# Two-layer graph network on one core: the zero-plane wait, the late-store wait and the last tile's product are moved

## Chip, cores and metric

The kernel runs on one core of one Trainium2 chip. The metric is the device time of one execution in microseconds, taken as the median of several runs. The engines are TensorE (PE), VectorE (DVE), ScalarE (ACT), GpSimd (POOL) and SyncE (SP). SP, ACT and POOL also issue the transfers.

## What is computed

There are N = 6250 nodes with 256 features and E = 206250 edges, sorted by destination. The first layer is a weighted neighbour sum with two dense products; the second is an equivariant message pass with 64 channels, a scalar and a three-vector each.

```python
h = relu(layernorm(x))
x = x + h @ W_self + segment_sum((h @ W_neighbor)[src] * edge_weight, dst) + bias
h = relu(layernorm(x))
up0, up1 = h0 @ W_up0, einsum(h1, W_up1)
tpw = mlp(edge_attr_16) @ M4              # 3 silu layers, 4 x 64 weights per edge
m0e = tpw[0]*x0*sh0 + tpw[3]*(x1 . sh1)/sqrt(3)     # x0, x1 = up0[src], up1[src]
m1e = tpw[1]*x0*sh1 + tpw[2]*x1*sh0
msg0, msg1 = segment_sum(m0e, dst), segment_sum(m1e, dst)
... node products of msg, a norm over all nodes, added to x
```

## The kernel before

The program is a row of blocks; between two blocks all engines meet at a barrier. The edges are cut into 202 units of 1024. Each engine runs its own hand-written order, and semaphores join them.

**First layer's edge block** (to about 1680 us). POOL gathers rows of `h` by indirect transfers (L611), PE sums them by destination with one-hot matrices (`sums`, L796), DVE adds the sums to `acc` (`add`, L937). Beside this run the edge network of the second layer (its results go to `r_tab`, 180 units) and the nodes' own product in 49 tiles: `tile_a` transposes a tile on PE (L827), DVE copies it (`tile_ht_copy`, L1008), `tile_b` multiplies it by W_self (L834), DVE adds it to x and the bias (`tile_out`, L1018), and ACT stores the result (`store_tile`, L679). At the end stand `LEFT` = 4 units with the last four tiles; for each, PE runs the sums of the first half (j = 0), `tile_a`, the sums of the second half (j = 1), and `tile_b`. Each of SP, ACT, PE and DVE counts up `settled1` when its part is over; ACT does so after the last tile's store has landed. POOL waits for all four, resets its queue, and the barrier follows.

**Node block** (1680 to 1773 us): the neighbour product, the second layer's layer norm, and the table `up_tab`.

**Second layer's edge block** (1773 to 3848 us). SP first loads two blocks of `h2t_tab` that a later block needs (`load_h2`, L1125, 400 KB each). Then `load_units` loads for each unit the indices (`in_src`, L1146), destinations and attributes (L1150) and radial rows (L1153) into two slots `s`. A load of indices waits until the gathers of the unit two before it have landed (L1145). POOL issues 8 gathers for each unit (L1181) as soon as the unit's indices are there and the products of the unit two before it are done. ACT scales the gathered rows (L1481), DVE forms the products (L1578 to L1587), PE makes the radial weights (L1513) and the sums by destination (L1526 to L1529), and DVE adds them to `acc` (L1598 to L1602).

Ahead of this, ACT fills plane 2 of `acc` with zeros (L1464), then the first 512 columns of plane 3 (L1465, which counts up `q_zero`). Those 512 columns hold `attr_l` and `r_l` of the late units: the 22 units whose radial rows the first layer did not make are made here, a quarter unit in each of the first `LR` = 90 rounds (a round is two units). `load_late` (L1140) loads a quarter's attributes into 32 rows of `attr_l`, PE runs three layers on it (`late_steps`, L1537), ACT applies silu and stores the quarter in `r_late` (`late_silu`, L1489 and L1491), which counts up `q_stored` by 16. The store of round k holds quarter k - 2. From round 90 on, the radial rows of a unit are read from `r_late` (`late_rows`).

SP waits for `q_zero` between `load_h2` and `load_units` (in the trace this wait stands on L454, where SP's next instruction is), and for all 90 stores between the two loops of `load_units` (L1163).

Of the kernel before, what the change touches and what calls it, by code (L numbers as in the profile page):

```python
# [23 lines left out]
NU = -(-E // (2 * SC))  # L24
# [3 lines left out]
ROUNDS = NU // 2  # L28
# [14 lines left out]
LEFT = NU - NPER * U - OFF  # L43
NR = NPER * VU + LEFT
LATE = NU - NR
LR = NR // 2
# [48 lines left out]
def build(nc, x, src, dst, attr16, attr4, weight, rec, w_self, w_nb, bias, w_up0, w_up1, m1, m2, m3, m4,  # L95
# [31 lines left out]
    with ExitStack() as ctx:  # L127
# [328 lines left out]
        s_turn = sem("s_turn")  # L456
# [81 lines left out]
        with nc.Block() as block:  # L538
# [214 lines left out]
            def _(pe):  # L753
# [31 lines left out]
                def sums(use, k9, i, j, part=(0, G)):  # L785

                    s = i % 2
                    if part[0] == 0:
                        pe.wait_ge(got1[s][j], k9 * (16 * G) + 16 * G)
                        if j == 0:  # L790
                            pe.wait_ge(hot1[s], use + 1)
                            pe.wait_ge(added1[s], use)
                    for g in range(*part):
                        q = j * G + g
                        for half in range(2):
                            mm = nc.tensor.matmul(sums_ps[s][:, half * WU:(half + 1) * WU], rows_1[:, s, q, half * P:(half + 1) * P],  # L796
                                                  hot_u[:, s, q, :], start=(q == 0 and half == 0), stop=(q == 7 and half == 1))
                    if part[1] == G:
                        mm.then_inc(summed1[s][j], 1)
# [22 lines left out]
                def tile_a(s, half, turn, n=P):  # L822

                    pe.wait_ge(tile_in[s], (pz * ((NTR + 1 - s) // 2) + half) * 32 + 32)
                    pe.wait_ge(tile_x1, turn)
                    for b in range(2):
                        mm = nc.tensor.transpose(tile_ps[:, b * P:b * P + n], ht_in[s][0:n, b * P:(b + 1) * P], ident[0:n, 0:n])  # L827
                    mm.then_inc(tile_tp, 1)
# [13 lines left out]
                with pe.Fori(0, passes(pe, 0)) as pz:  # L842
                    pe.wait_ge(fresh1, pz)
                    pe.sem_inc(s_turn, 1)
                    first(0, pz * (NR // 2), pz * NR)
                    group(pz * NG)
                    pe.wait_ge(r1_ready, pz * NR + 1)
                    first(1, pz * (NR // 2), pz * NR)
                    second(pz * NR)
                    pe.wait_ge(group_cols, pz * NG + 1)  # L850
                    tile_a(0, 0, pz * NTR)
                    pe.wait_ge(r1_ready, pz * NR + 2)
                    tile_b(pz * NTR)
                    with pe.Fori(0, NPER) as k:
                        for i in range(U):
                            use = pz * R1 + k * UP + i // 2
                            k9 = k * UP + i // 2
                            spot = SPOTS[BUILDS[i]]
                            c = B_SUM[i]
                            tile = pz * NTR + k * len(TILED) + (TILED.index(i) + 1 if i in TILED else 0)  # L860
                            for j in range(2):
                                m = V_SUM[i] + j
                                if j < STEPS[i]:
                                    step_a(k, m)
                                for _ in range(spot[2 * j]):
                                    chunk(k, c)
                                    c += 1
                                sums(use, k9, i, j, (0, G // 2))
                                if j < STEPS[i]:
                                    step_b(k, m)  # L870
                                sums(use, k9, i, j, (G // 2, G))
                                if j == 0 and i in TILED:
                                    if TILED.index(i) == 0:
                                        pe.wait_ge(group_cols, pz * NG + k + 1)
                                    n = TILED.index(i) + 1
                                    tile_a(n % 2, k * (len(TILED) // 2) + n // 2, tile)
                                if j == 0 and HIS[i]:
                                    dense(k, i)
                                if j == 0 and i == S_FROM + 2:
                                    pe.wait_ge(tile_x1, pz * NTR + k * len(TILED) + (len(TILED) + 1))  # L880
                                    group(pz * NG + k + 1)
                                for _ in range(spot[2 * j + 1]):
                                    chunk(k, c)
                                    c += 1
                            if i in TILED:
                                tile_b(tile)
                    for e in range(LEFT):
                        use, k9 = pz * R1 + (NPER * UP + e // 2), NPER * UP + e // 2
                        tile = pz * NTR + (NTR - LEFT + e)
                        if e < 2:  # L890
                            step_a(NPER, e)
                        elif e == 2:
                            pe.wait_ge(r2_ready, pz * NR + (NR - 1))
                            second(pz * NR + (NR - 1))
                        if e < 2:
                            step_b(NPER, e)
                        else:
                            pe.wait_ge(r3_ready, pz * NR + (NR - LEFT + e))
                            third(e % 2, pz * NR + (NR - LEFT + e))
                        sums(use, k9, e, 0)  # L900
                        if e == 0:
                            pe.wait_ge(group_cols, pz * NG + NG)
                        n = P if e < LEFT - 1 else NLAST
                        tile_a((NTR - LEFT + e) % 2, (NTR - LEFT + e) // 2, tile, n)
                        sums(use, k9, e, 1)
                        tile_b(tile, n)
                    pe.sem_inc(settled1, 1)

            @block.vector
# [225 lines left out]
        def load_units(sp, S, edge_views, rads, edge_used):  # L1135

            def load_late(pz, k):

                sp.wait_ge(q_z, pz * LR + k)
                sp.dma_start(attr_l[0:P // 4, :], attr_q[ds(NR * 4 + k, 1), :, :].rearrange("o p n -> (o p) n")).then_inc(q_attr, 16)  # L1140

            def load(u, pz, k, s, late=False):
                use = pz * ROUNDS + k
                for j in range(2):
                    sp.wait_ge(S["got"][s][j], k * (16 * G))  # L1145
                sp.dma_start(idx[:, s, :].rearrange("p (j g) -> p j g", g=G), unit_of(src_u, u)).then_inc(S["idx"][s], 16)  # L1146
                for used in edge_used:
                    sp.wait_ge(used[s], use)
                for to, view in edge_views:
                    sp.dma_start(to[:, s, :].rearrange("p (j g) -> p j g", j=2), unit_of(view, u)).then_inc(S["edge"][s], 16)  # L1150
                sp.wait_ge(S["rad_used"][s], use)
                for to, of in rads(u, s, late):
                    sp.dma_start(to, of).then_inc(S["rad"][s], 16)  # L1153

            with sp.Fori(0, passes(sp, 1)) as pz:
                sp.wait_ge(S["fresh"], pz)
                sp.sem_inc(s_turn, 1)
                with sp.Fori(0, LR) as k:
                    for s in range(2):
                        load(k * 2 + s, pz, k, s)  # L1160
                    load_late(pz, k)
                sp.wait_ge(q_stored, pz * (16 * LR) + 16 * LR)
                sp.sem_inc(s_turn, 1)  # L1163
                with sp.Fori(LR, ROUNDS) as k:
                    for s in range(2):
                        load(k * 2 + s, pz, k, s, late=True)
                sp.sem_inc(S["settled"], 1)

        def gather_units(pool, S, table, taken, waiters):
# [277 lines left out]
        with nc.Block() as block:  # L1447
            @block.sync
            def _(sp):
                for s in range(2):  # L1450
                    load_h2(sp, s, s)
                sp.wait_ge(q_zero, 1)
                load_units(sp, S3, ((dsti, dst_u), (sh, a4_u)),
                           lambda u, s, late: [(r3[:, s].rearrange("p (q n) -> p q n", q=4), late_rows(u)) if late
                                               else (r3[:, s], row_of(r_tab, u))],
                           [S3["hot"], [scaled[s][1] for s in range(2)]])
# [501 lines left out]
```

## Time and profile before

| | us |
|---|---|
| median of 3 runs (3975.66 to 3977.35) | 3975.77 |
| the profiled execution's own time | 3986.15 |
| its span, first to last instruction | 3984.3 |
| start and checks | 0 to 55 |
| first layer's edge block | 55 to 1680 |
| node block | 1680 to 1773 |
| second layer's edge block | 1773 to 3849 |
| last block (node products, norm, output) | 3849 to 3984 |

The stages are read from the places where the barriers stand. Times inside the trace are microseconds from the span's start. A profiled execution takes 0.26% longer than the median of the others. The granted TensorE clock is 0.983 of full speed over the span.

### The profile page before, as it was taken

The numbers are of one execution on the slowest core, as the hardware profiler recorded it, in microseconds if no ns is written. First come the engines' busy times: TensorE is split into PE (matmuls) and PEld (weight loads), VectorE is DVE, ScalarE is ACT, GpSimd is POOL, SyncE is SP. The second block draws the span as 40 slices with busy tenths as digits, with TensorE's granted clock in tenths as the row PEclk, the third lists the DMA queues.
The fourth block names the chain that finished last, engine by engine and source line by source line (L and its number), as shares of the span: only waits on it lengthen the run. The fifth ranks groups of instructions, "written<-read, shape, count | busy, mean of one in ns | idle before, by whom it ended". The sixth has DMA issues, their size and how long they took to land. (4 is left out here: it accounts for less than half of the span.)

```text
span 3984.3 us, 89589 instructions
## 1 busy us (share of the span) xinstructions
PE 3659.2 (92%) x23708; PEld 2894.3 (73%) x23708; DVE 2945.7 (74%) x8002; ACT 2107.6 (53%) x6899; POOL 2789.5 (70%) x2932
## 2 busy tenths in 40 slices
PE   3999999999999999879999999999999999998987
PEld 2878877877887887767777677777776777776677
DVE  7675576576567557458888888888888888887867
ACT  5453454354345345265666566666665666665544
POOL 6777777777777777517777777777777777776730
PEclk9999999999999999999999999999999999999998
DMA  7555555555555555575555555555555555554553
GB/s 221 153 164 150 148 165 149 152 160 156 146 156 160 152 149 165 151 246 134 136 137 137 136 137 137 137 135 137 137 137 137 137 137 137 136 136 120 133 141 109
DMA packets 515999, 588.04 MB, mean 148 GB/s; under 512 B 250621, under 2 KB 374737, under 8 KB 515634
## 3 DMA queue, kind: packets, MB, share of 16 engines
q0 software_dynamic: 139472, 378.40, 35.0%
q1 hardware_dynamic: 329450, 146.47, 13.3%
q10 hardware_dynamic: 46812, 60.03, 4.2%
q8 instruction: 119, 1.95, 0.2%
q14 instruction: 146, 1.20, 0.1%
HBM read 492.35 MB, written 92.25 MB: 147 GB/s over the span
## 5 line engine op out<-in xcount | busy, mean ns | idle before, releaser
L1181 POOL DMA_INDIRECT work<-up_tab,work x1616 | 1545.9, 957 | 512.5 <-issue 453.6
L1481 ACT ACTIVATE work<-work 128x64 f32<-128x64 f32 x4848 | 1201.4, 334 | 822.6 <-DMA work<-up_tab,work 822.6
L611 POOL DMA_INDIRECT acc<-h_tab,rec_sb x1264 | 1199.8, 949 | 429.5 <-issue 391.6
L1526 PE MATMUL ps<-mlp,work 128*128 128x128 f32 x3232 | 755.5, 316 | 126.3 <-DVE work L1587 121.5
L1513 PE MATMUL ps<-m_diag,work 128*128 128x512 f32 x1616 | 806.0, 622 | 15.8 <-DMA work<-r_tab 15.8
L1526 PEld LDWEIGHTS ps<-mlp,work 128*128 128x128 f32 x3232 | 493.3, 192 | 378.1 <-issue 274.8
L796 PEld LDWEIGHTS ps<-work,acc 128*128 128x128 f32 x5056 | 633.4, 193 | 144.2 <-issue 111.9
L796 PE MATMUL ps<-work,acc 128*128 128x128 f32 x5056 | 650.5, 276 | 19.5 <-DVE work L923 13.7
L1529 PE MATMUL ps<-mlp,work 128*128 128x32 f32 x3232 | 629.5, 277 | 0.0
L1528 PE MATMUL ps<-mlp,work 128*128 128x32 f32 x3232 | 497.8, 236 | 0.0
L1529 PEld LDWEIGHTS ps<-mlp,work 128*128 128x128 f32 x3232 | 493.7, 193 | 0.0
L1528 PEld LDWEIGHTS ps<-mlp,work 128*128 128x128 f32 x3232 | 493.6, 193 | 0.0
L648 ACT ACTIVATE edge_sb<-edge_sb 128x128 bf16<-128x128 bf16 x1059 | 347.1, 393 | 241.3 <-DVE edge_sb L945 229.3
L1513 PEld LDWEIGHTS ps<-m_diag,work 128*128 128x128 f32 x1616 | 280.8, 194 | 214.8 <-issue 198.9
L923 DVE TENSOR_SCALAR work<-ps,edge_sb,rec_sb 128x128 f32<-128x128 f32 x1264 | 427.9, 403 | 8.0 <-DVE work L980 1.8
L1585 DVE TENSOR_TENSOR work<-ps,work 128x768 f32<-128x768 f32 x404 | 384.0, 951 | 0.0
L1578 DVE TENSOR_TENSOR work<-work 128x256 f32<-128x256 f32 x404 | 171.9, 425 | 253.3 <-ACT work L1481 247.4
L937 DVE TENSOR_TENSOR acc<-acc,ps 128x256 f32 x158 | 66.5, 421 | 294.5 <-PE ps L796 237.1
L956 DVE TENSOR_TENSOR acc<-acc,ps 128x343 f32 x352 | 181.4, 515 | 135.6 <-PE ps L806 130.0
L1582 DVE TENSOR_TENSOR work<-ps,work 128x512 f32<-128x512 f32 x404 | 276.3, 684 | 2.1 <-PE ps L1513 2.0
L1214 DVE TENSOR_TENSOR mlp<-mlp,work 128x512 f32<-128x512 f32 x404 | 260.0, 685 | 0.0
L816 PE MATMUL ps<-acc,work 128*128 128x136 f32 x2156 | 258.8, 279 | 0.0
(248 smaller groups left out, 4236.6 us busy)
## 6 DMA issues: line engine op xcount, KB each, us to landing
r_tab<-acc ACTq DMA_DIRECT2D x180, 256.0 KB
work<-r_tab SPq DMA_DIRECT2D x180, 256.0 KB
work<-up_tab,work POOLq DMA_INDIRECT x1616
acc<-h_tab,rec_sb POOLq DMA_INDIRECT x1264
mlp<-in_edge_attr SPq DMA_DIRECT2D x177, 64.0 KB
h_tab<-work SPq DMA_DIRECT2D x10, 640.0 KB, 8.0
acc<-h2t_tab SPq DMA_DIRECT2D x16, 400.0 KB, 3.6
work<-x_tab SPq DMA_DIRECT2D x1, 6400.0 KB, 22.4
```

Of the source, the lines that this page charges most:

```text
L611: pool.indirect_dma_start(out=rows_1[:, s, q, :], out_offset=None, in_=h_tab, in_offset=bass.IndirectOffsetOnAxis(ap=rec_i[:, i, q:q + 1], ...
L648: last = nc.scalar.activation(hot_lo[:, c % 2, w, :], hot_lo[:, c % 2, 3, :], ACT.Copy, scale=cols[:, 2 + w, c % GC:c % GC + 1])
L796: mm = nc.tensor.matmul(sums_ps[s][:, half * WU:(half + 1) * WU], rows_1[:, s, q, half * P:(half + 1) * P], hot_u[:, s, q, :], start=(q == ...
L923: last = nc.vector.tensor_scalar(hot_u[:, s, q, :], ps[:, IOTA, 0:WU], rel_1[:, q:q + 1], rec_1[:, r, 16 + q:17 + q], ALU.is_equal, ALU.mult)
L1181: pool.indirect_dma_start(out=rows_g[:, s, q, :], out_offset=None, in_=table, in_offset=bass.IndirectOffsetOnAxis(ap=idx[:, s, q:q + 1], a ...
L1481: last = nc.scalar.activation(x1s[:, j, v, g, :], rows_g[:, s, q, (v + 1) * C:(v + 2) * C], ACT.Copy, scale=sh[:, s, a:a + 1])
L1513: mm = nc.tensor.matmul(ps[:, 2 * j + two, :], r3[:, s, (2 * j + two) * P:(2 * j + two + 1) * P], m4_diag[:, :, :].rearrange("p h d -> p ( ...
L1526: nc.tensor.matmul(bank[:, 0:4 * W], pair[:, 2, :], hot[:, 1:5, :].rearrange("p a w -> p (a w)"), start=(g == 0), stop=False)
L1528: nc.tensor.matmul(bank[:, 4 * W:5 * W], pair[:, 0, :], hot[:, 0, :], start=False, stop=False)
L1529: mm = nc.tensor.matmul(bank[:, 5 * W:6 * W], pair[:, 1, :], hot[:, 0, :], start=False, stop=(g == G - 1))
L1582: nc.vector.tensor_tensor(to[:, :, 0:6:5, :], t[:, :, 0:2, :], bc(up[:, :, 0, :], 2, 2), ALU.mult)
L1585: nc.vector.tensor_tensor(to[:, :, 1:4, :], bc(t[:, :, 3, :], 2, 3), up[:, :, 1:4, :], ALU.mult)
```

## The change

Three edits. First, SP's wait for `q_zero` moves from ahead of all loads of the second layer into `load_late`, which is the only load whose target lies in the zeroed plane; it is then met once in each of the 90 rounds. Second, the wait for the late stores is split: the first late loop starts when 82 of 90 stores have landed and runs rounds 90 to 99 (units 180 to 199, stores 2 to 81), and the last round is written out behind a wait for all 90. Third, in the first layer's last unit (e = 3) PE runs `tile_b` ahead of the sums of the second half and not behind them.

```diff
                         tile_a((NTR - LEFT + e) % 2, (NTR - LEFT + e) // 2, tile, n)
+                        if e == LEFT - 1:
+                            tile_b(tile, n)
                         sums(use, k9, e, 1)
-                        tile_b(tile, n)
+                        if e < LEFT - 1:
+                            tile_b(tile, n)
...
             def load_late(pz, k):
+                sp.wait_ge(q_zero, 1)
                 sp.wait_ge(q_z, pz * LR + k)
...
                     load_late(pz, k)
+                sp.wait_ge(q_stored, pz * (16 * LR) + 16 * (LR - 8))
+                sp.sem_inc(s_turn, 1)
+                with sp.Fori(LR, ROUNDS - 1) as k:
+                    for s in range(2):
+                        load(k * 2 + s, pz, k, s, late=True)
                 sp.wait_ge(q_stored, pz * (16 * LR) + 16 * LR)
                 sp.sem_inc(s_turn, 1)
-                with sp.Fori(LR, ROUNDS) as k:
-                    for s in range(2):
-                        load(k * 2 + s, pz, k, s, late=True)
+                for s in range(2):
+                    load(NU - 2 + s, pz, ROUNDS - 1, s, late=True)
...
                     load_h2(sp, s, s)
-                sp.wait_ge(q_zero, 1)
                 load_units(sp, S3, ((dsti, dst_u), (sh, a4_u)),
```

## Rows read from the trace of the kernel before

**Rows 1.** Busy time by engine in the second layer's edge block: span, engines, clock, DMA.

```profile
1773.30:3848.66 2075.36, 1934.71 (x11852) 1438.90 (x11852) 1724.79 (x4448) 1242.53 (x4942) 1545.91 (x1616) 0.98 0.51 134
```

**Rows 2.** POOL's gathers: all of L1181, then its waits for indices (total, times, longest).

```profile
L1181 POOL DMA_INDIRECT work<-up_tab,work x1616: 942/949/1487, 1783.5 to 3830.4; - x180
...
POOL work L1181 <- DMA work<-in_src: 55.5, 117, 10.5
```

**Rows 3.** Timeline of POOL around round 90: start, duration, idle before.

```profile
3597.65 0.95 POOL L1181 DMA_INDIRECT work<-up_tab,work  x1 [0.30 <-issue]
3608.47 0.95 POOL L1181 DMA_INDIRECT work<-up_tab,work  x1 [9.87 <-DMA work<-in_src]
...
3615.99 1.44 POOL L1181 DMA_INDIRECT work<-up_tab,work  x1 [0.30 <-issue]
```

**Rows 4.** Timeline of ACT and SP around round 90.

```profile
3590.36 2.97 ACT L1481 ACTIVATE work<-work 128x64 f32<-128x64 f32 x12 [1.88 <-DMA work<-up_tab,work]
...
3603.88 0.34 ACTq L1491 DMA_DIRECT2D r_late<-acc  x1
...
3605.88 0.38 SPq L1146 DMA_DIRECT2D work<-in_src  x1
```

**Rows 5.** Waits of SP's queue: total, times, longest.

```profile
SPq L1163 <- DMA r_late<-acc: 19.6, 1, 19.6
...
SPq L454 <- ACT acc L1465: 4.8, 1, 4.8
```

**Rows 6.** Timeline of SP, ACT and POOL where the second layer's edge block starts.

```profile
1773.29 1.31 SPq L1125 DMA_DIRECT2D acc<-h2t_tab  x2
...
1778.74 0.61 ACT L1465 ACTIVATE acc<-ident 128x512 f32<-128x512 f32 x1
...
1780.81 0.41 SPq L1146 DMA_DIRECT2D work<-in_src  x1
...
1783.46 0.95 POOL L1181 DMA_INDIRECT work<-up_tab,work  x1 [10.54 <-DMA work<-in_src]
...
1790.55 2.97 ACT L1481 ACTIVATE work<-work 128x64 f32<-128x64 f32 x12 [9.68 <-DMA work<-up_tab,work]
```

**Rows 7.** Slices of the same start: engines as in rows 1, clock, DMA share, GB/s.

```profile
1777.50:1778.00 0.50, 0.00 (x0) 0.00 (x0) 0.00 (x0) 0.50 (x1) 0.00 (x0) 0.50 0.18 58
...
1781.50:1782.00 0.50, 0.00 (x0) 0.00 (x0) 0.00 (x0) 0.00 (x0) 0.00 (x0) 0.50 0.09 3
```

**Rows 8.** Timeline of PE, DVE and ACT at the end of the first layer's edge block.

```profile
1665.54 0.56 PE L827 MATMUL ps<-ident,acc 106*128 106x106 f32 x2
1668.96 3.78 PE L796 MATMUL ps<-work,acc 128*128 128x128 f32 x16 [2.86 <-DMA acc<-h_tab,rec_sb]
1672.54 1.82 PE L834 MATMUL ps<-ws_sb,mlp 128*106 128x256 f32 x4
...
1662.65 0.42 DVE L1018 TENSOR_TENSOR mlp<-acc,ps 128x256 f32<-128x256 f32 x1 [5.21 <-DMA x_tab<-mlp]
...
1666.14 0.38 DVE L1008 COPY mlp<-ps 128x212 f32<-128x212 f32 x1 [2.15 <-PE ps L827]
...
1674.56 0.42 DVE L1018 TENSOR_TENSOR mlp<-acc,ps 106x256 f32<-106x256 f32 x1 [7.71 <-PE ps L834]
1675.47 0.42 DVE L937 TENSOR_TENSOR acc<-acc,ps 128x256 f32 x1 [0.49 <-issue]
...
1675.01 0.51 ACTq L679 DMA_DIRECT2D x_tab<-mlp  x1
```

**Rows 9.** The barrier behind it (L538): each engine's queue drained, duration ns, start.

```profile
L538 DVEq DRAIN  x1: 17/17/17, 1677.3 to 1677.3; - x1
L538 ACTq DRAIN  x1: 14/14/14, 1679.1 to 1679.1; - x1
L538 POOLq DRAIN  x1: 55/55/55, 1679.8 to 1679.8; - x1
```

**Rows 10.** Slices of the first layer's end, columns as in rows 7.

```profile
1668.00:1669.00 1.00, 0.04 (x1) 0.04 (x1) 0.00 (x0) 0.00 (x0) 0.00 (x0) 0.50 0.10 27
```

## The prediction

> **What bounds the kernel now.** I read the busy times by stage first. In the second layer's edge block, 2075 of the 3984 us, PE is busy 1935 us, DVE 1725, POOL 1546 [rows 1]. That would name PE as the bound, so the waits come next: POOL waited for indices 55.5 us in all, of which one wait was 10.5 us [rows 2]. The timeline around the other long one shows POOL starting a gather as 0.95 us of work after 0.30 us of its own issue, back to back [rows 3]. From the first gather at 1783.46 to the 1440th (the last of unit 179) at 3597.65 there are 1439 steps, so 1.2607 us each, 10.09 us for a unit. PE needs 1935 / 202 = 9.6 us for a unit. So POOL's issue sets the pace of this block, PE is close behind, and what moves POOL's clock by a microsecond moves the end of the block by one. POOL's pace is broken in two places: before the first gather (10.54 us idle) [rows 6] and before unit 180 (9.87 us) [rows 3]. The changed waits stand in just these two places: SP's waits show 4.8 us for the zeroing and 19.6 us for the late stores [rows 5]. For the third edit I read the end of the first layer's edge block and its barrier [rows 8, 9].
>
> The sum is made against the profiled execution's own time, 3986.15 us (span 3984.3). It is 0.26% above the median of the runs, 3975.77, and microseconds are carried over one to one. About 0.2%, 8 us, is what a measurement of this kernel can tell from no change.
>
> **The late stores.** SP may load the indices of unit 180 once the gathers of unit 178 have landed. That was by 3590.36, when ACT's scaling of its second half began [rows 4]. But SP stood until the 90th store, issued at 3603.88, had landed, and issued the load at 3605.88; POOL began at 3608.47, 2.59 us after the issue [rows 3, 4]. In the changed kernel SP needs 82 stores. One is issued in each round of about 20 us, and the 89th was issued a round before the 90th, so the 82nd is more than 100 us old and the wait is nothing. The load goes out at about 3590.6, the indices are good at 3590.6 + 2.6 = 3593.2, and POOL wants them at 3597.65 + 1.25 = 3598.9: 5.7 us in hand. So 9.87 - 0.30 = 9.57 us of idle time goes. The second wait, for all 90 stores, is met ten rounds, 200 us, later, and is nothing. After the restart three gathers took 1.44, 1.47 and 1.30 us instead of 0.95 (one of them is shown), while PE and DVE came back from the stop; from 3608.47 to 3830.4 the 175 steps took 221.9 us, against 175 x 1.2607 = 220.6 [rows 2, 3]. Without a stop I expect no restart either: another 1.3 us. Bounds 9.6 (the slow gathers stay) and 11.0; I take 10.8, near the upper end, since the ordinary pace of 1439 steps is the nearest row. What is late next: PE has 10.1 - 9.6 = 0.5 us a unit in hand, and gets 22 more units at that pace, with less work in them since the late steps are over.
>
> **The zeroed plane.** SP issued the two h2 loads until 1773.29 + 1.31 = 1774.60, then stood until ACT's second zeroing ended at 1779.35, and issued the first indices at 1780.81, 1.46 us after the release; POOL began 2.65 us after that [rows 6]. Changed, the 1.46 us follow the h2 loads at once: indices issued at 1776.06, and POOL at 1778.71 if nothing stands in the way, a gain of 4.75 us. Something may: the h2 bytes still move until 1777.5 to 1778.0 [rows 7]. Before, the first index bytes showed in the slice from 1781.5, 1.5 to 1.96 us ahead of the first gather; if they now start only at 1778.0, POOL begins at 1779.5 to 1780.0, a gain of 3.5 at the least. I take 4.2 between the two. Who is late next: ACT is through with its zeroing and a table load by about 1781, and its first scaling, 7.1 us after the first gather, moves from 1790.55 to 1786.3, so ACT is not late [rows 6]. The radial rows, destinations and attributes move with the indices on the same queue. `load_late` is reached after nine issues, at about 1780.9, when the zeroing is over, so the moved wait stops nobody; behind it on SP stand only the loads of unit 2, which need gathers to land first. Its 89 repeats are cost-free as long as SP has its 5.7 us in hand per unit; if each took a tenth of a us and that cover were gone, they would be 9 us.
>
> By the Trainium skill ("DMA: Bandwidth & Descriptors", section "Queues, rings and completion order") descriptors of one ring are consumed in ring order, and SP's transfers share a row of rings. That speaks against this edit: the indices would stand behind all of the 800 KB, and the gain would be 3.5 to 4.2 us instead of 4.75.
>
> **The last tile's product.** At the end of the first layer's edge block PE waits 2.86 us for the last gathers, sums for 3.78, then runs the product for 1.82; DVE's `tile_out` follows at 1674.56, ACT issues the last store at 1675.01, and ACT's queue is drained, the store landed, at 1679.1 [rows 8, 9]. DVE's own tail is over at 1677.3, so the store ends last; POOL then takes 0.7 us more. Changed, the product needs DVE's copy, done at 1666.14 + 0.38 = 1666.52, and runs from about 1666.6 to 1668.4, inside PE's idle time before 1668.96. The sums keep their time and end at 1672.74. `tile_out` needs the earlier tile's store (such a store once kept it 5.21 us [rows 8]); by 1669.0 hardly a byte is moving [rows 10], so it runs by 1669.5 at the latest, and the store, 4.5 us from `tile_out` to the drained queue (1674.56 to 1679.1), is in by 1674.0. DVE's last add now starts 0.2 us after the sums, at 1672.94, and DVE is drained 1.83 us after that start (1675.47 to 1677.3), at 1674.77. That is the new last one: 1679.1 - 1674.77 = 4.3 us. Bounds: if unprofiled gathers land 2 us earlier, the product is in the sums' way by 1.4 us and the gain is 2.9; if PE, whose granted clock stands at half (1.2 GHz) here [rows 10], is at full, the sums lose half of 3.78 and the store, at 1673.1 to 1674.0, ends last: 5 to 6. I take 4.3. All later blocks begin at the barrier and shift as they are.
>
> **Sum.** 10.8 + 4.2 + 4.3 = 19.3 us: 3986.15 becomes 3966.9 for a profiled execution, and 3975.77 becomes 3956.5. The bounds give 9.6 + 3.5 + 2.9 = 16.0 and 11.0 + 4.75 + 6.0 = 21.8, so 3954.0 to 3959.8.
>
> **The rivals.** (a) The start's gain does not last: POOL starts early, but then stands before the third unit because a product is late. For it: PE is at 95% of POOL's pace. Against: the products' data all move with the gathers. Time: 15.1 us gained, 3960.7.
>
> (b) The early product stands in the way: PE works in order, so a copy later than 1668.9 would hold back the sums that DVE's tail waits for, and the third gain would be gone: 15.0 us, 3960.8. Against it are 0.5 us of room.
>
> (c) The h2 loads stand wholly ahead of the first indices, which start to move only at 1778.0 and bring POOL in at 1780.0 [rows 6, 7]: the second term is 3.5 and the time 3957.2. For it: the indices follow on the same queue. Against: nearly all of the h2 bytes are over by 1777.5, and indices issued at 1776.06 would not have moved before about 1777 in any case. The Trainium skill's ring order, named above, is the rule that speaks for it.
>
> (d) The late rounds stall again: the loads of unit 180 are on time, but some later wait, such as the separate code of the last round, stops POOL for several us. Then 8.5 from the other two and some 3 of the 10.8: 3964. Against it: the indices have 5.7 us in hand.
>
> (e) Slower: the stop was a breather. Without it the late rounds' loads, in rows a quarter as long, would meet gathers that lag, and POOL's step would grow. To make the whole slower by 8 us the 176 gathers would each have to take (19.3 + 8) / 176 = 0.155 us longer, 1.416 and not 1.261. The late rounds of before ran at 1.268 with the restart in it, so nothing points there.
>
> (f) Nothing changes, because a later wait binds at each of the three places: a time within 0.2%.
>
> **Chances.** Forecast 0.49, (c) 0.30, (a) 0.06, (b) 0.06, (d) 0.04, (e) 0.02, (f) 0.03. The range of 8 in 10 reaches from the forecast's bounds to (a) and (b): 3953.5 to 3961.5. Faster: 0.49 + 0.30 + 0.06 + 0.06 + 0.04 = 0.95, less 0.01 for a (d) that ends within 8 us; same 0.04, slower 0.02.
>
> **What would show it.** In the changed kernel's profile: no idle time of POOL over about 1 us between the first gather and the last; SP's wait on the late stores gone; the first gather about 6.0 us behind the start of the h2 issue (10.17 before [rows 6]), 5.4 if h2 is not in the way at all and 6.7 if it stands wholly ahead; in the first layer the L834 of the last tile before the last L796, and DVE's queue, not ACT's, drained last, some 4 us earlier. The prediction is wrong if POOL shows idle time that it did not have, if the mean step after unit 180 is above 1.27 us, or if another queue's wait fills one of the three places.

## The result, and the profile after

| | before | after |
|---|---|---|
| median of 5 runs, us | 3975.77 (3973.76 to 3977.35) | 3957.51 (3951.25 to 3961.33) |
| ratio, 95% interval | | 0.9949 (0.9938 to 0.9960) |
| profiled execution, span | 3984.3 | 3958.9 |

The medians stand 18.3 us apart, the ratio gives 20.3 us with an interval of 15.9 to 24.6, and 19.3 had been forecast. It is a gain of half a per cent, clear of the noise. The two profiled spans stand 25.4 us apart, since the profiled execution of before was 10 us above its median. So the spans have to be taken apart before a term can be read from them. I cut both traces at the same events:

| stretch | before | after | difference |
|---|---|---|---|
| start to the last 16 sums of the first layer | 1668.96 | 1667.18 | -1.78 |
| start of the last 16 sums to the barrier's end (SP's first issue behind it) | 11.11 | 5.83 | **-5.28** |
| node block | 93.22 | 93.94 | +0.72 |
| h2 issue to the first gather | 10.17 | 5.86 | **-4.31** |
| first gather to the last of unit 179 | 1814.19 | 1810.84 | -3.35 |
| from there to the first gather of unit 180 | 10.82 | 1.25 | **-9.57** |
| first gather of unit 180 to the last gather | 221.91 | 220.86 | **-1.05** |
| last gather to the last block | 18.28 | 17.98 | -0.30 |
| last block | 135.6 | 135.2 | -0.5 |

The bold rows are the three edits: 5.28 for the last tile's product, 4.31 for the zeroed plane, and 9.57 + 1.05 = 10.62 for the late stores, 20.2 us in all. The rest, 5.2 us, lies in places that no edit touches, most of it in POOL's ordinary pace, 1.2584 us a gather here against 1.2607 in the trace before.

All of POOL's gathers of the second layer after, and its waits for indices (total, times, longest); they answer to [rows 2]:

```profile
L1189 POOL DMA_INDIRECT work<-up_tab,work x1616: 942/946/1489, 1772.8 to 3805.8; - x180
...
POOL work L1189 <- DMA work<-in_src: 46.1, 132, 6.2
```

The longest wait is the one before the first gather, 6.2 us in place of 10.5; the long one in the middle is gone. The timeline of POOL, SP and ACT after, around unit 180, answers to [rows 3, 4]:

```profile
3583.65 0.95 POOL L1189 DMA_INDIRECT work<-up_tab,work  x1 [0.30 <-issue]
3584.90 0.95 POOL L1189 DMA_INDIRECT work<-up_tab,work  x1 [0.30 <-issue]
...
3576.57 0.38 SPq L1150 DMA_DIRECT2D work<-in_src  x1
...
3580.63 0.37 SPq L1157 DMA_DIRECT2D work<-r_late  x1
...
3589.93 0.34 ACTq L1498 DMA_DIRECT2D r_late<-acc  x1
```

The indices of unit 180 are issued at 3576.57, 13.4 us before the 90th store. POOL takes the step from unit 179 to unit 180 as any other. SP's list of waits has no entry for the late stores any more.

The start of the second layer after, which answers to [rows 6]:

```profile
1766.95 1.31 SPq L1128 DMA_DIRECT2D acc<-h2t_tab  x2
1769.99 0.41 SPq L1150 DMA_DIRECT2D work<-in_src  x1
...
1772.41 0.61 ACT L1472 ACTIVATE acc<-ident 128x512 f32<-128x512 f32 x1
...
1772.81 0.95 POOL L1189 DMA_INDIRECT work<-up_tab,work  x1 [6.17 <-DMA work<-in_src]
...
1779.87 2.97 ACT L1488 ACTIVATE work<-work 128x64 f32<-128x64 f32 x12 [5.33 <-DMA work<-up_tab,work]
```

POOL now starts while ACT is still zeroing plane 3, and ACT is free at 1774.5, 5.3 us before it has anything to scale.

The end of the first layer after (timelines of PE and DVE, then the queues drained at the barrier), which answers to [rows 8, 9]:

```profile
1661.55 3.57 PE L796 MATMUL ps<-work,acc 128*128 128x128 f32 x16 [2.87 <-DMA acc<-h_tab,rec_sb]
1664.91 0.51 PE L827 MATMUL ps<-ident,acc 106*128 106x106 f32 x2
1665.88 1.11 PE L834 MATMUL ps<-ws_sb,mlp 128*106 128x256 f32 x4 [0.47 <-DVE mlp L1011]
1667.18 2.05 PE L796 MATMUL ps<-work,acc 128*128 128x128 f32 x16 [0.19 <-DMA acc<-h_tab,rec_sb]
...
1667.50 0.42 DVE L1021 TENSOR_TENSOR mlp<-acc,ps 106x256 f32<-106x256 f32 x1 [1.34 <-DMA x_tab<-mlp]
1669.38 0.42 DVE L940 TENSOR_TENSOR acc<-acc,ps 128x256 f32 x1 [1.46 <-PE ps L796]
...
L538 DVEq DRAIN  x1: 17/17/17, 1671.2 to 1671.2; - x1
L538 ACTq DRAIN  x1: 14/14/14, 1672.0 to 1672.0; - x1
L538 POOLq DRAIN  x1: 55/55/55, 1672.7 to 1672.7; - x1
```

The product runs in what was PE's idle time, though with little room: the sums behind it waited another 0.19 us for their gathers. But the last 16 sums take 2.05 us where before they took 3.78: in this execution PE's granted clock was at its upper level there. So ACT's store, not DVE's last add, ends last, at 1672.0. The timeline alone cannot say whether the changed order brought the clock up.

### The profile page after: what moved, and what is told of

It reads as the page before. It is cut to its first block and busy times, and to the rows that moved or that the text cites. A ratio compares the mean times of both kernels' runs of the same rounds, so it can differ in the third digit from the quotient of the medians.

```text
span 3958.9 us, 89574 instructions
## 1 busy us (share of the span) xinstructions
PE 3655.9 (92%) x23708; PEld 2892.3 (73%) x23708; DVE 2942.6 (74%) x8002; ACT 2106.7 (53%) x6899; POOL 2782.3 (70%) x2932
## 3 DMA queue, kind: packets, MB, share of 16 engines
q1 hardware_dynamic: 329450, 146.47, 13.4%
q8 instruction: 119, 1.95, 0.2%
```

## Experiments

**The late stores alone.** The split wait and the written-out last round, with the other two edits undone:

```diff
+                sp.wait_ge(q_stored, pz * (16 * LR) + 16 * (LR - 8))
...
+                with sp.Fori(LR, ROUNDS - 1) as k:
...
                 sp.wait_ge(q_stored, pz * (16 * LR) + 16 * LR)
```

> Only the split wait for the late stores; the other two edits are undone. Theory (POOL's issue sets the pace, so a stop of POOL is worth its own length): POOL shows no idle time over 1 us at unit 180, the step from the last gather of unit 179 to the first of unit 180 is 1.25 us instead of 10.82, and the whole gains 9.6 to 11.0 us, 3965 to 3966. Rival (the stop was a breather that PE and DVE used): the step of the 175 gathers behind unit 180 is above 1.27 us and the gain is under 7 us. In the first layer's end the order is the old one, so this is also a second look at the last tile's product behind the sums: if PE's clock there is half again, the last 16 sums take 3.8 us and the product 1.8.

Measured: 3965.75 us against 3977.92 of before, ratio 0.9975 (0.9965 to 0.9985), so a gain of 9.9 us (6.0 to 13.9). The timelines of POOL at unit 180 and of PE at the end of the first layer:

```profile
3589.51 0.95 POOL L1185 DMA_INDIRECT work<-up_tab,work  x1 [0.30 <-issue]
3590.76 0.95 POOL L1185 DMA_INDIRECT work<-up_tab,work  x1 [0.30 <-issue]
...
1661.11 3.58 PE L796 MATMUL ps<-work,acc 128*128 128x128 f32 x16 [2.41 <-DMA acc<-h_tab,rec_sb]
...
1666.51 2.05 PE L796 MATMUL ps<-work,acc 128*128 128x128 f32 x16 [1.64 <-DMA acc<-h_tab,rec_sb]
1668.40 1.03 PE L834 MATMUL ps<-ws_sb,mlp 128*106 128x256 f32 x4
```

The step is 1.25 us, and the 175 steps behind it took 1.2569 us each. The breather is out: without a stop the pace is no worse. And here, in the old order, the last sums took 2.05 us too. So the upper clock level does not need the changed order.

**The zeroed plane alone:**

```diff
             def load_late(pz, k):
+                sp.wait_ge(q_zero, 1)
...
-                sp.wait_ge(q_zero, 1)
                 load_units(sp, S3, ((dsti, dst_u), (sh, a4_u)),
```

> Only the moved wait for the zeroed plane; the stop at unit 180 and the old order of the last tile are back. Theory: the first gather comes 5.4 to 6.7 us behind the start of the h2 issue instead of 10.17, POOL shows no new idle time up to unit 180, and the whole gains 3.5 to 4.75 us, 3971 to 3972. Rival (the start's gain does not last, as PE is close behind POOL): POOL idles for some microseconds before the third or a later unit and the gain is under 1 us.

Measured: 3973.42 us, ratio 0.9985 (0.9976 to 0.9994), a gain of 6.0 us (2.4 to 9.5); the 3.5 to 4.75 lie inside. Timelines of SP and POOL:

```profile
1770.97 1.31 SPq L1125 DMA_DIRECT2D acc<-h2t_tab  x2
1774.01 0.41 SPq L1147 DMA_DIRECT2D work<-in_src  x1
...
1777.03 0.95 POOL L1182 DMA_INDIRECT work<-up_tab,work  x1 [6.37 <-DMA work<-in_src]
...
3597.89 0.94 POOL L1182 DMA_INDIRECT work<-up_tab,work  x1 [9.92 <-DMA work<-in_src]
```

The first gather comes 6.06 us after the h2 issue began, and POOL idles in no other place up to unit 180, where the old stop is back with the same 9.9 us. An early start is kept, not lost.

**The last tile's product alone:**

```diff
+                        if e == LEFT - 1:
+                            tile_b(tile, n)
                         sums(use, k9, e, 1)
-                        tile_b(tile, n)
+                        if e < LEFT - 1:
+                            tile_b(tile, n)
```

> Only the last tile's product ahead of the last sums. Order theory: the time from the start of the last sums to the barrier falls from 11.1 to 6.8 us with the sums at 3.8 us, by the order alone. Clock theory (the product fills PE's idle time and PE's granted clock is at its upper level when the sums begin): the sums take 2.0 us and the time to the barrier is 5.8 us, as in the changed kernel, ACT's queue drained last. The whole gains 4.3 by the one and 5.3 by the other, less up to 0.7 for a slower start of the next block: 3971 to 3972. Rival (the copy is late and the product holds the sums back): the sums wait on PE's own order and the gain is under 1 us.

Measured: 3971.85 us, ratio 0.9990 (0.9981 to 0.9999), a gain of 4.0 us (0.4 to 7.6). PE's timeline at the end of the first layer:

```profile
1657.44 3.53 PE L796 MATMUL ps<-work,acc 128*128 128x128 f32 x16 [2.37 <-DMA acc<-h_tab,rec_sb]
...
1661.62 1.11 PE L834 MATMUL ps<-ws_sb,mlp 128*106 128x256 f32 x4 [0.47 <-DVE mlp L1011]
1663.67 2.05 PE L796 MATMUL ps<-work,acc 128*128 128x128 f32 x16 [0.93 <-DMA acc<-h_tab,rec_sb]
```

The sums took 2.05 us, as by the clock theory. The barrier's end came 4.92 us after their start, 0.9 us sooner than it said, and DVE's queue, not ACT's, was drained last, by 0.2 us. The theory's cause, the filling, is tested by the next runs. The third rival is out: PE waits for the gathers here, not on its own order.

The three single gains, 9.9 + 6.0 + 4.0, add up to 19.9 us, as much as the whole change gives (20.3 by its ratio).

**A filler in the old order**, run twice. In the kernel before, PE computes the last tile's product once more ahead of the last sums, into a bank that nobody reads:

```diff
+                        if e == LEFT - 1:
+                            pe.wait_ge(tile_ht, tile + 1)
+                            for b in range(2):
+                                nc.tensor.matmul(ps[0:n, AB, 0:D], hT[:, b * P:b * P + n], ws_sb[:, b, :], ...)
                         sums(use, k9, e, 1)
                         tile_b(tile, n)
```

> The kernel before, with two more matmuls of PE in its idle time ahead of the last sums (the last tile's product a first time, into a PSUM bank that nobody reads; the output is the same). The order of sums and product is the old one. Filling theory (work in that idle time is what brings PE's granted clock to its upper level): the last 16 sums take 2.05 us, the product behind them 1.03, the time from the start of these sums to the barrier is 8.6 us. Rival (the level depends on where the clock fell: full again if it fell ahead of the sums of the first half, which then take 3.5 us and more, half if it fell within them, about 3 us): the filler changes nothing, and a first half of about 3 us goes with 3.8 us for the last sums and 11.1 to the barrier. In neither case does it come to the 5.7 us of the changed order.

> The same program as the filler run ahead, a second look, since the clock's level differed between executions: the same two readings.

Single times, 3981.29 and 3973.80 us, say nothing here; the timeline of PE and one slice (engines, clock, DMA) of the first run do:

```profile
1662.92 3.43 PE L796 MATMUL ps<-work,acc 128*128 128x128 f32 x16 [2.75 <-DMA acc<-h_tab,rec_sb]
1666.15 0.56 PE L827 MATMUL ps<-ident,acc 106*128 106x106 f32 x2
1667.18 1.11 PE L908 MATMUL ps<-ws_sb,mlp 128*106 128x256 f32 x4 [0.47 <-DVE mlp L1012]
1668.49 2.05 PE L796 MATMUL ps<-work,acc 128*128 128x128 f32 x16 [0.20 <-DMA acc<-h_tab,rec_sb]
...
1666.80:1668.40 1.60, 1.11 (x4) 0.60 (x4) 0.66 (x2) 0.00 (x0) 0.00 (x0) 1.00 0.46 38
```

The last sums were fast, but the clock was up (1.00) in the slice in which the filler only began, so the filler cannot have raised it. The first half took 3.43 and 3.64 us and the last sums 2.05 and 1.95, which is what the rival says as well. By itself this pair of runs does not settle it. That the order counts, it does show: from the start of the last sums to the barrier it was 8.67 and 8.53 us, where the changed order took 5.83 in the profile after.

**Waiting for 89 stores** in place of 82, with the rest as in the changed kernel:

```diff
-                sp.wait_ge(q_stored, pz * (16 * LR) + 16 * (LR - 8))
+                sp.wait_ge(q_stored, pz * (16 * LR) + 16 * (LR - 1))
```

> The changed kernel with the first wait of the late rounds raised from 82 stores to 89; the last round still waits for all 90. Theory (only the 90th store, which ACT issues about 13 us after SP could go on, was late; the 89th is a round old by then): no idle time of POOL at unit 180, the step there 1.25 us, time as the changed kernel, 3952 to 3961. Rival (several of the last stores land late, and the margin of eight is needed): POOL idles 1 us or more before unit 180, and SP shows a wait on the late stores.

Measured: 3954.13 us, ratio 0.9949 (0.9933 to 0.9964), the changed kernel's own. Timelines of POOL at unit 180 and of PE at the end of the first layer, with two slices (engines, clock, DMA), of the product and of the last sums, and the queues drained at the barrier:

```profile
3580.13 0.95 POOL L1189 DMA_INDIRECT work<-up_tab,work  x1 [0.30 <-issue]
3581.38 0.95 POOL L1189 DMA_INDIRECT work<-up_tab,work  x1 [0.30 <-issue]
...
1659.44 2.05 PE L796 MATMUL ps<-work,acc 128*128 128x128 f32 x16 [2.71 <-DMA acc<-h_tab,rec_sb]
...
1662.15 1.11 PE L834 MATMUL ps<-ws_sb,mlp 128*106 128x256 f32 x4 [0.47 <-DVE mlp L1011]
1664.90 3.68 PE L796 MATMUL ps<-work,acc 128*128 128x128 f32 x16 [1.63 <-DMA acc<-h_tab,rec_sb]
...
1662.00:1663.20 1.20, 1.05 (x4) 0.60 (x4) 0.43 (x2) 0.00 (x0) 0.00 (x0) 1.00 1.11 177
...
1665.00:1668.00 3.00, 3.00 (x15) 3.00 (x16) 0.10 (x1) 0.00 (x0) 0.00 (x0) 0.50 0.09 26
...
L538 ACTq DRAIN  x1: 14/14/14, 1669.2 to 1669.2; - x1
L538 DVEq DRAIN  x1: 17/17/17, 1670.5 to 1670.5; - x1
```

One store less was enough: the whole stop came from the 90th. And the filling theory ends here. With the product in PE's idle time as in the changed kernel, the last sums still ran at the lower level (0.50, 1.2 GHz): the clock had not yet fallen when the first half ran (2.05 us), stood at 1.00 through the product and the idle time behind it, and fell as the second half began (0.55 from 1664.90 to 1666.00). So filling is not enough for the upper level, and by the run with the late stores alone it is not needed. Whether it changes how often either level comes, ten executions do not tell, and why the clock falls where it does stays open. In the ten profiled executions the first half's time goes with the level of the second, whatever the order: 2.05, 2.05, 2.88, 3.04 us went with last sums of 3.5 to 3.8 us, and 3.43 to 3.68 with 1.95 to 2.05.

**The h2 loads behind all other loads**, in the changed kernel:

```diff
-                for s in range(2):
-                    load_h2(sp, s, s)
                 load_units(sp, S3, ...)
+                for s in range(2):
+                    load_h2(sp, s, s)
```

> The changed kernel, with the two h2 loads moved from ahead of all loads of the second layer to behind them. If the h2 bytes were what kept the first indices (ring order), the 2.8 us from the issue of the indices to the first gather fall to 2.65 or less; whatever they do, the h2 issue itself (1.3 us) no longer stands ahead of the indices. So the first gather comes 4.1 us behind the block's start instead of 5.9, and the whole gains another 1.5 to 1.8 us, 3955.5 to 3956. Rival: the transfer at the end meets the last block's 6400 KB load and PE waits longer there for h2, which gives the gain back.

Measured: 3956.33 us, ratio 0.9950 (0.9937 to 0.9964). Timelines of ACT, SP and POOL at the start of the second layer:

```profile
1763.36 5.54 ACT L1471 ACTIVATE acc<-ident 128x6400 f32<-128x6400 f32 x1 [4.80 <-PEq L1275]
...
1764.75 0.40 SPq L1150 DMA_DIRECT2D work<-in_src  x1
...
1767.33 0.95 POOL L1189 DMA_INDIRECT work<-up_tab,work  x1 [4.29 <-DMA work<-in_src]
```

The first gather comes 3.97 us behind the block's start (ACT's zeroing), 1.9 us sooner than in the changed kernel, as expected; the last block is no longer (134.6 us, against 135.6 before and 135.2 after). What the whole gains by it is below what these runs can tell: the medians of the changed kernel, of the run with 89 stores and of this one are 3957.5, 3954.1 and 3956.3. It beats the kernel before, and it is not shown to beat the changed one.

**The x2 load later**, on top of the former:

```diff
+                load_next(1, 3)
                 sp.dma_start(X2, rows(x2_tab, 0, T)).then_inc(u_x2, 16)
-                with sp.Fori(1, NB // 2) as k: ...
+                load_next(3, NB // 2)
```

`load_next(1, 3)` issues the first four h2 loads of the loop.

> The kernel with the h2 loads moved behind the second layer's loads, and in the last block the 6400 KB load of x2 issued behind the first four h2 loads of the loop and not ahead of them. Theory (the first h2 load of the loop stands behind the 6400 KB and takes 10.4 us, and PE waits 2.5 us for it): the first h2 load lands in about 4 us, PE does not wait for it, and the whole gains 2.5 us on the kernel it is built on: 3953 to 3955. Rival: the 6400 KB come later and keep a later h2 load or the last additions waiting, and the gain is given back.

Measured: 3962.36 us, ratio 0.9969 (0.9957 to 0.9981): slower than what it was built on. PE's longest wait for an h2 load in the last block, and that load from its issue to its landing (from the chain of waits), first of the kernel with h2 last, then of this one:

```profile
3842.44 3.03 PE L1720 MATMUL ps<-acc,sc_sb 128*128 128x200 f32 x8 [2.52 <-DMA acc<-h2t_tab]
...
3831.99 10.41 DMA acc<-h2t_tab
```

```profile
3873.50 3.03 PE L1725 MATMUL ps<-acc,sc_sb 128*128 128x200 f32 x8 [11.00 <-DMA acc<-h2t_tab]
...
3854.57 18.89 DMA acc<-h2t_tab
```

The early h2 loads were free of the 6400 KB, but the load issued 4.7 us behind it had most of it ahead: 18.9 us from issue to landing instead of 10.4, and PE stood for 11.0 us instead of 2.5. The rival held. In each of the ten profiled executions that h2 load landed 1.1 to 1.3 us after the 6400 KB had (which took 21.2 to 22.4 us), whether it was issued 4.7 or 12 us behind them. By these rows it counts how much work PE has in hand until the 6400 KB have landed; of the two places tried, the start of the block is the better.

## Why the prediction was right, and where a step was off

**What bounds the block.** That POOL's issue sets the pace held in every run: each stop of POOL that was taken away came back at its full length, as far as intervals of 4 us to either side tell, and the early start was not lost. Rivals (a), (d) and (e) are out by the runs with one edit each.

**The late stores** (10.8 us forecast). The stop of 9.57 us went, exactly: the step into unit 180 was 10.7 to 10.9 us in five executions with the old wait and 1.25 in five without. The restart was a little smaller than the 1.2 us that I took: with the stop the late gathers took 1.2646 us each and the early ones 1.2592 (means of five), without it 1.2590 and 1.2587, so 175 x (0.0054 - 0.0003) = 0.9 us. Single slow gathers remain without a stop (three late steps above 1.4 us in the profile after, four before), so that the restart is what made the difference of 0.9 us is not shown. The measured term is 9.6 + 0.9 = 10.5 us, inside the bounds of 9.6 and 11.0.

**The zeroed plane** (4.2 us). The time from the start of the h2 issue to the first gather was 10.09 us in the mean of five executions with the old wait (10.04 to 10.17) and 5.97 in three with the new one (5.86 to 6.06): 4.1 us. The parts were off in small ways. The indices were issued 3.04 us after the h2 issue began and not 2.77, since SP's read of the pass count took 0.74 us behind the h2 issue in place of 0.47. From there to the first gather it was 2.82 to 3.02 us, against 2.52 and 2.58 with the h2 loads moved behind. So h2 ahead of the indices costs 0.2 to 0.5 us there: neither nothing nor all of rival (c)'s price, whose 6.7 us for the first gather were not seen. The Trainium skill's rule that descriptors of a ring are consumed in ring order ("DMA: Bandwidth & Descriptors", section "Queues, rings and completion order") agrees with a delay. The traces say how little of the 800 KB was left to wait for: in the profile before, with nothing ahead, the 4 KB of indices moved 1.0 to 1.5 us behind their issue, and in the three executions with the new wait only some 46 to 71 KB of h2 still moved later than 1.0 us behind that issue, the last of them at 1.4 to 1.6 us.

**The last tile's product** (4.3 us). The mechanism held: the product went into PE's idle time, the store started earlier, and rival (b) did not come. One sub-step failed: I took the lower clock for the last sums and so named DVE's queue as the last to drain. In the profile after, the clock was at its upper level and ACT's store ended last, the case that I had given as the upper bound of 5 to 6 us. And the room for the product was smaller than the 0.5 us that I had set against rival (b): 0.19 us in the profile after, 0.63 to 1.63 in the four other executions of the new order. Compared at like level, from the start of the last sums to the barrier's end, in us:

| clock at the last sums | old order | new order | gain |
|---|---|---|---|
| lower | 11.11, 11.21 | 6.36, 6.55 | 4.7 |
| upper | 8.53 to 8.67 (3 executions) | 4.92 to 5.83 (3) | 3.1 |

At the lower level, the one of the sum, the term is 4.7 (4.3 forecast), and there DVE's queue is the last to drain, 1.3 us behind ACT's in the run with 89 stores; at the upper one it is 3.1, and ACT's store ended last in two executions of three. The 5.28 us of the two profiles are a difference of levels in part.

**The sum.** 10.5 + 4.1 + 3.1 to 4.7 is 17.7 to 19.3 us; the medians gave 18.3, and 19.3 was forecast. That the two lie within 1 us is in part luck: POOL's ordinary pace, between 1.2577 and 1.2607 us a gather from one execution to the next, is worth 0.003 x 1440 = 4.3 us, as much as an edit, the third term differs by 1.6 us with the clock's level, and the runs after spread over 10 us.

## What to carry to other kernels

First look for the engine that never waits; then a wait anywhere else is worth just the idle time that it makes there. A wait for a whole count, put ahead of work that needs the early part of it, is worth as much as its last item is late; one item less was enough here, so ask which item is the late one. And before a difference of two profiles is put down to an edit, cut both at the same events: a fifth of this one lay in places that no edit had touched.

## What the runs showed of the hardware

- PE's granted clock at the end of the first layer stood at either level from one execution to the next of the same order of work, worth 1.4 to 1.8 us on 16 sums (1.95 to 2.05 us against 3.48 to 3.78). In ten executions of ten it went with the sums of the half ahead: 2.05 to 3.04 us there went with the lower level, 3.43 to 3.68 with the upper one, with or without work in the idle time between.
- SP's read of a word of SBUF into a register took 0.74 us right behind the issue of two 400 KB loads, and 0.47 us otherwise (three executions against five).
- A 400 KB load that was issued 4.7 us behind a 6400 KB one on the same queue took 18.9 us, and 10.4 to 12.6 us when it was issued 11 to 12 us behind. In all ten executions it landed 1.1 to 1.3 us after the large one.
